# GpSimd's x sums of the first phase cut from 1024 to 512 columns and reordered

### Which function is being tuned?

```python
x: (16, 1024, 32, 32) f32;  Wt, Wp, Wg: (512, 1024);  Wz: (1024, 512)

t = jnp.einsum('oc,bchw->bohw', Wt, x)
p = jnp.einsum('oc,bchw->bohw', Wp, x)
g = jnp.einsum('oc,bchw->bohw', Wg, x)
# tf, pf, gf: t, p, g flattened per image; a = alphas, o = 0, 1, 2
att = jnp.einsum('bkn,bn->bk', p_taylor, gf)      # p_taylor[:, o] = a[o] * pf ** o
y   = jnp.einsum('bk,bkn->bn', att, t_taylor)     # t_taylor[:, o] = a[o] * tf ** o
z   = jnp.einsum('oc,bchw->bohw', Wz, y)
mu  = jnp.mean(z, axis=(1, 2, 3), keepdims=True)
var = jnp.mean((z - mu) ** 2, axis=(1, 2, 3), keepdims=True)
return (z - mu) * jax.lax.rsqrt(var + EPS) * gn_w + gn_b + x
```

### What does the change do?

GpSimd's sums of x blocks are issued as 16 instructions of one chunk (128x512) per image in place of 8 of two chunks (128x1024). The first two kinds alternate for each chunk (R11 chunk, RT chunk, next chunk), the last two run through the four chunks each. Each instruction waits for the split of its own chunk in place of the split of a pair, and the counts that ScalarE and the load queue wait for follow: ScalarE's rounding of chunk k now waits for the sum of that chunk and not for the pair's. Elements, operations and buffers are the same.

```diff
@@ load_b
-                sp.wait_ge(b_summed, 8 * (b - 1) + 8)
+                sp.wait_ge(b_summed, 16 * (b - 1) + 16)
@@ b_split (ScalarE)
                 elif j == 1:
-                    act.wait_ge(b_summed, 8 * b + 2 * (k // 2) + 2)
+                    act.wait_ge(b_summed, 16 * b + 2 * k + 2)
                 elif j == 3:
-                    act.wait_ge(b_summed, 8 * b + 5 + k // 2)
+                    act.wait_ge(b_summed, 16 * b + 8 + k + 1)
                 elif j == 4:
-                    act.wait_ge(b_summed, 8 * b + 2 * (k // 2) + 1)
+                    act.wait_ge(b_summed, 16 * b + 2 * k + 1)
                 else:
-                    act.wait_ge(b_summed, 8 * b + 7 + k // 2)
+                    act.wait_ge(b_summed, 16 * b + 12 + k + 1)
@@ GpSimd
-            def b_sum(dst, in0, in1, c, op):
-                d, i0, i1 = (flat_t[:, 4 * buf + 2 * c:4 * buf + 2 * c + 2, :] for buf in (dst, in0, in1))
+            def b_sum(dst, in0, in1, k, op):
+                d, i0, i1 = (flat_t[:, 4 * buf + k, :] for buf in (dst, in0, in1))
                 nc.gpsimd.tensor_tensor(d, i0, i1, op).then_inc(b_summed, 1)
             def b_sums(b):
-                for c in range(2):
-                    if isinstance(b, int) and c == 0:
+                for k in range(KB):
+                    if isinstance(b, int) and k < 2:
                         pool.wait_ge(b12_early, 16)
                     else:
                         pool.wait_ge(b_landed[R12], 16 * b + 16)
-                    pool.wait_ge(b_lo_ready, KB * STAGES * b + 2 * c + 2)
-                    b_sum(R11, R12, R11, c, ALU.subtract)
-                    if isinstance(b, int) and c == 0:
+                    pool.wait_ge(b_lo_ready, KB * STAGES * b + k + 1)
+                    b_sum(R11, R12, R11, k, ALU.subtract)
+                    if isinstance(b, int) and k < 2:
                         pool.wait_ge(b22_early, 16)
                     else:
                         pool.wait_ge(b_landed[R22], 16 * b + 16)
-                    pool.wait_ge(b_summed, 8 * b + 2 * c + 1)
-                    b_sum(RT, R22, R11, c, ALU.subtract)
+                    pool.wait_ge(b_summed, 16 * b + 2 * k + 1)
+                    b_sum(RT, R22, R11, k, ALU.subtract)
...
-                for c in range(2):
-                    pool.wait_ge(b_summed, 8 * b + 4)
-                    b_sum(R12, R22, R12, c, ALU.subtract)
-                for c in range(2):
+                for k in range(KB):
+                    pool.wait_ge(b_summed, 16 * b + 8)
+                    b_sum(R12, R22, R12, k, ALU.subtract)
+                for k in range(KB):
                     pool.wait_ge(b_landed[R21], 16 * b + 16)
-                    pool.wait_ge(b_lo_ready, KB * (STAGES * b + 1) + 2 * c + 2)
-                    b_sum(RT, R21, RT, c, ALU.subtract)
+                    pool.wait_ge(b_lo_ready, KB * (STAGES * b + 1) + k + 1)
+                    b_sum(RT, R21, RT, k, ALU.subtract)
```

### What does the profiler show before the change?

The page is one execution under the profiler, slowest core; times in us unless marked ns, Lnnn a source line. Parts: engine busy times, 40 slices in busy tenths (PEclk is TensorE's granted clock), DMA queues, the critical chain, the costliest instruction groups (busy, mean ns, idle before and its releaser), DMA issues.

```text
span 2721.8 us, 33927 instructions
## 1 busy us (share of the span) xinstructions
PE 2584.7 (95%) x11202; PEld 2123.0 (78%) x11202; DVE 1979.6 (73%) x2789; ACT 878.1 (32%) x1295; POOL 570.6 (21%) x274
## 2 busy tenths in 40 slices
PE   6999999999999999999999999999999999999995
PEld 5778777777877777778888777877787778777784
DVE  8776677777666777776677767776777667776868
ACT  4222222222222222223432443334333433244333
POOL 4321223333212333320110111011100111011102
PEclk8999999999999999999999999999999999999998
DMA  4111111111111111112333443335333443244334
GB/s 155 47 47 62 63 46 62 46 46 46 62 62 47 61 53 49 48 50 93 140 116 104 168 172 130 122 135 181 139 122 124 178 163 124 102 170 170 126 133 159
DMA packets 111385, 280.56 MB, mean 103 GB/s; under 512 B 7840, under 2 KB 7840, under 8 KB 111264
## 3 DMA queue, kind: packets, MB, share of 16 engines
q1 hardware_dynamic: 93984, 216.04, 23.4%
q10 hardware_dynamic: 17280, 62.92, 5.8%
HBM read 211.82 MB, written 67.11 MB: 102 GB/s over the span
## 4 chain that ended last, share of the span: by engine, by line
PE 68%; DVE 13%; issue 10%; ACT 5%; ACTq 1%; DVEq 0%; POOL 0%; POOLq 0%
PE bank_b L355 12%; PE bank_a L355 12%; PE bank_a L356 11%; PE bank_b L356 11%; PE bank_a L357 11%; PE bank_b L357 11%; ACT fin L671 3%; DVE flat_t L810 3%; DVE split_b L792 3%; DVE fin L1008 2%; DVE flat_t L798 1%; DVE y_lo L924 1%; ACTq L676 1%; DVE x_lo L909 1%; ACT x_hi L611 1%
## 5 line engine op out<-in xcount | busy, mean ns | idle before, releaser
L792 DVE TENSOR_TENSOR split_b<-flat_t,split_b 128x512 fp32r<-128x512 f32 x448 | 442.2, 993 | 351.1 <-ACT split_b L535 350.9
L535 ACT CAST split_b<-flat_t 128x512 fp32r<-128x512 f32 x448 | 279.5, 625 | 902.7 <-PE bank_a L357 429.5
L1188 POOL TENSOR_TENSOR flat_t<-flat_t 128x1024 f32<-128x1024 f32 x128 | 349.0, 2736 | 867.0 <-DVE split_b L792 862.7
L355 PE MATMUL bank_b<-split_b,split_a 128*128 128x512 f32 x768 | 301.3, 392 | 28.9 <-DVE split_b L792 28.8
L355 PE MATMUL bank_a<-split_b,split_a 128*128 128x512 f32 x768 | 302.3, 394 | 21.9 <-DVE split_b L792 21.5
L356 PE MATMUL bank_a<-split_b,split_a 128*128 128x512 f32 x768 | 301.1, 392 | 0.0
L357 PE MATMUL bank_a<-split_b,split_a 128*128 128x512 f32 x768 | 301.0, 392 | 0.0
L356 PE MATMUL bank_b<-split_b,split_a 128*128 128x512 f32 x768 | 300.0, 391 | 0.0
L357 PE MATMUL bank_b<-split_b,split_a 128*128 128x512 f32 x768 | 300.0, 391 | 0.0
L1222 POOL TENSOR_TENSOR y_raw<-y_raw 128x1024 f32<-128x1024 f32 x64 | 185.1, 2892 | 297.8 <-DVE y_raw L917 269.1
L924 DVE TENSOR_TENSOR y_lo<-y_raw,y_hi 128x512 fp32r<-128x512 f32 x218 | 181.6, 857 | 88.0 <-ACT y_hi L651 88.0
(11 more groups left out here) (119 smaller groups left out, 5019.6 us busy)
## 6 DMA issues: line engine op xcount, KB each, us to landing
x_raw<-in_x_dram SPq DMA_DIRECT2D x132, 512.0 KB, 3.7
flat_t<-in_x_dram SPq DMA_DIRECT2D x61, 1024.0 KB, 4.9
fin<-in_x_dram SPq DMA_DIRECT2D x120, 512.0 KB, 5.9
out_dram<-fin ACTq DMA_DIRECT2D x116, 512.0 KB, 4.4
flat_t<-in_x_dram SPq DMA_DIRECT2D x4, 512.0 KB, 9.8
flat_t<-in_wpg_t_dram SPq DMA_DIRECT2D x4, 512.0 KB, 10.6
z_sb<-in_wt_t_dram SPq DMA_DIRECT2D x4, 512.0 KB, 4.9
z_sb<-in_wz_t_dram SPq DMA_DIRECT2D x4, 512.0 KB, 6.3
```

Of the source, the lines that this page charges most:

```text
L355: nc.tensor.matmul(bank, hi_w, hi_x, start=first, stop=False, skip_group_check=resumed)
L535: nc.scalar.copy(b_hi[:, k, :], flat_t[:, 4 * B_FROM[j] + k, :]).then_inc(b_hi_ready, 1)
L792: nc.vector.tensor_tensor(b_lo[:, k, :], flat_t[:, 4 * B_FROM[j] + k, :], b_hi[:, k, :].bitcast(FP32), ALU.subtract).then_inc(b_lo_ready, 1)
L1188: nc.gpsimd.tensor_tensor(d, i0, i1, op).then_inc(b_summed, 1)
```

### How long did it take before?

| | before |
|---|---|
| time, median of 3 | 2722.09 us |
| profiled execution: own time / span | 2723.58 us / 2721.8 us |
| TensorE matmul busy | 2584.7 us (95%) |
| VectorE busy | 1979.6 us (73%) |
| ScalarE busy | 878.1 us (32%) |
| GpSimd busy | 570.6 us (21%) |
| GpSimd's x sums (L1188), 128 of 128x1024 | 349.0 us, mean 2736 ns |
| mean granted clock of TensorE | 0.977 |

### Faster or slower?

The edit saved 1.0% of the run time.

| | before | after |
|---|---|---|
| time, median of 5 | 2722.09 us (2716.85 to 2723.83) | 2693.27 us (2690.51 to 2695.69) |
| ratio, 95% interval | | 0.9898, 0.9885 to 0.9912 |
| profiled execution: own time / span | 2723.58 / 2721.8 us | 2695.69 / 2693.8 us |
| first matmul of the second phase starts | 1284.0 us | 1253.3 us |
| GpSimd's x sums (L1188) | 128, 349.0 us | 256, 417.3 us |

Waits of TensorE after the change (PE: matmuls, PEld: weight loads) from 100 to 1230 us: in all, times, longest, in us. The rows answer to the earlier trace rows.

A forecast was written before the change was run, and what follows sets the result against it. TensorE was taken to pace the first phase, and only its waits to count: 2722.1 - 29.6 = 2692.5 us. Likeliest 2693 us, range 2686 to 2713 us.

The forecast's parts named there:

- The wait that ended last: At the split of stage 1's third chunk, VectorE ends last, not ScalarE's wait for GpSimd.
- One VectorE instruction per GpSimd instruction: Three VectorE SBUF instructions, 2.83 to 2.89 us each, each last about one GpSimd sum of 2.72 us.
- The three instructions: VectorE's three SBUF instructions in a row during GpSimd's sums: about 4.5 us in place of 8.6 us.
- The wait is gone with room to spare: TensorE's 2.0 us wait for stage 1's third chunk vanishes, as VectorE's three instructions end 4 us earlier.
- The way to a slower kernel that the prediction named: Sums slow stage 0's splits too; a second wait of about 1 us per image, about 2737 us; slower 0.07.
- GpSimd's work: GpSimd's total work on the sums stays the same: 2 x 1.29 = 2.59 us against 2.72 us.
- GpSimd's start one chunk earlier: GpSimd starts its sums one chunk earlier and its total work stays the same, so no later sum is late.
- What an image lost beside the wait: First phase, per image: 78.4 us against 76.1 us of matmuls, less 2.0 us; left as it is.

### Why was the prediction right?

**Main cause.** In the first phase TensorE waited once per image, in 15 images, for VectorE's split of one x chunk (the third of stage 1; the split forms the low part that the matmuls multiply), 2.0 us each, 29.6 us in all. The split was late because it and the two product sums ahead of it ran beside GpSimd's 128x1024 sums and took 2.83 to 2.89 us each; the same instructions take 0.68 us when GpSimd is idle. The change halved GpSimd's instructions, VectorE's fell to 1.77 us, and the waits went. Runs show that this is the cause and not only beside it. With the sums cut in two and nothing else changed (order, start and waits for pairs as before) the kernel took 2687.9 us. With the long sums kept, but those of R12 held back until stage 1 was split, the three VectorE instructions took 0.68 us each and the kernel 2688.5 us. With only the sums of the first two kinds short and the others long, the three took 2.88 us again, a wait of 1.0 us per image stayed, and the kernel took 2706.2 us. The kernel before took 2721.2 us beside these runs.

**The wait that ended last.** The prediction took VectorE, and not ScalarE's 3.3 us wait for GpSimd in the same place, as what ends TensorE's wait. Right: in the run with the sums only cut, ScalarE waited for GpSimd for 101.3 us in place of 49.3 us, and TensorE for nothing.

**One VectorE instruction per GpSimd instruction.** Predicted, from durations that were about equal (2.72 and 2.85 us). The measured pair after the change fits: 1.67 us per GpSimd instruction, 1.77 us per VectorE instruction with both inputs in SBUF. That the two engines take turns is read from these equal durations; the traces do not show the turns themselves. Instructions that read one input from PSUM (`add_bank`, L798) keep 0.68 us in every run, also while GpSimd is busy:

```profile
L798 DVE SCALAR_TENSOR_TENSOR flat_t<-bank_a,flat_t x144: 674/685/687, 108.4 to 1213.3; 128x512 f32<-128x512 f32 x144
L810 DVE SCALAR_TENSOR_TENSOR flat_t<-flat_t x176: 676/687/2890, 100.3 to 1224.5; 128x512 f32<-128x512 f32 x176
```

These are the groups of the kernel before, 100 to 1230 us (min/median/max ns): the one with an input in PSUM never exceeds 687 ns, the one with both in SBUF reaches 2890 ns. The Trainium skill, page "SBUF — State Buffer", section "Who interferes with whom", says that a VectorE instruction with two SBUF inputs contends with a GpSimd instruction that reads SBUF, that one with at most one SBUF input, outside the 2-port performance modes, does not, and that the port pair they share is an exclusive lock. The rows agree (687 ns against 2890 ns, and 2.88 or 1.77 us by the length of GpSimd's instruction).

**Terms that were mis-sized.** The mechanism was right, but that the time was met within 1 us is luck: the errors offset each other.
- The three instructions were put at 4.5 us and took 5.3 us (1.78 + 1.77 + 1.77): the estimate used GpSimd's 1.29 us alone plus 0.2 us, while the two engines slow each other, and GpSimd's instruction took 1.67 us.
- "The wait is gone with room to spare" holds for the third chunk (split done at 732.11 us, 2.3 us before its matmul). The fourth chunk behind it then became the last one: images were 76.45 us apart, where the two kernels without any wait show 76.16 us, so 0.29 us per image or about 4 us were left.
- The way to a slower kernel that the prediction named was that the sums slow the splits of stage 0 as well and a second wait of about 1 us joins the old one. A second wait came, of 0.4 to 0.5 us at the fourth chunk of stage 1, but in place of the old one. Of the splits of stage 0 the last two took 1.77 us each, where before they took 2.88 and 0.68 us.
- GpSimd's work was said to stay the same; it rose from 349.0 to 417.3 us, off the path that sets the end.
- GpSimd's start one chunk earlier was counted as harmless. Together with the alternation and the waits for single chunks, from which no run separates it, it is a small loss with short sums: the kernel with the sums only cut reached the second phase at 1248.0 us, the changed one at 1253.3 us. In the latter, five of VectorE's last six SBUF instructions ahead of stage 1 took 1.77 us, in the former four of them, and VectorE came to the critical product sums 1.1 us later. Whole times point the same way (2687.9 and 2693.3 us), but their ratios to the kernel before, 0.9876 and 0.9898, have intervals that overlap.
- What an image lost beside the wait (78.4 us against 76.1 us of matmuls, less the 2.0 us) was said to stay, and it hung on the wait. In the kernel before, the first matmul behind the wait started 2.36 us after the one ahead of it and the next 0.33 us later, in place of 0.227 us each: 2.24 us lost by a wait of 2.0 us. In the two runs without any wait of TensorE (sums only cut, or R12's sums held back), images are 76.16 us apart, 2.27 us less than the 78.43 us of before; over the phase that is about 4 us more than the wait alone.
- Beside this, two of the 15 images took 1.6 us more than the others before, and the granted clock was low behind their wait. In the one looked at closely, matmuls started 0.43 us apart in place of 0.23 us.

TensorE's timeline of the kernel before around the wait in an image at full clock:

```profile
671.04 0.39 PE L357 MATMUL bank_b<-split_b,split_a 128*128 128x512 f32 x1
673.40 0.50 PE L355 MATMUL bank_b<-split_b,split_a 128*128 128x512 f32 x1 [1.97 <-DVE split_b L792]
673.73 0.39 PE L356 MATMUL bank_b<-split_b,split_a 128*128 128x512 f32 x1
```

The windows of the kernel before show the low clock (us, busy times with counts, granted clock, DMA share, GB/s); both follow a 2.0 us wait:

```profile
751.90:755.00 3.10, 3.10 (x8) 2.43 (x9) 3.10 (x8) 0.00 (x0) 1.31 (x1) 0.50 0.00 0
673.40:676.50 3.10, 3.10 (x14) 2.55 (x15) 3.10 (x8) 0.03 (x1) 1.25 (x1) 1.00 0.00 0
```

In the first stretch the clock is 0.50, the level of 1.2 GHz, with 8 matmuls; in the second it is 1.00 with 14. After the change no such stretch shows between the images' starts (all 76.4 to 76.5 us apart).

**The sum.** In the two traces the first phase is 30.7 us shorter (1284.0 to 1253.3 us) and the second 2.7 us longer (1437.8 to 1440.5 us). The 14 distances between images give the first figure: 14 times 1.98 us (78.43 to 76.45 us) and twice 1.6 us are 30.9 us. The change doesn't touch the second phase; the mean granted clock there is 0.97 before and 0.96 after, and its matmuls are busy for 3.0 us more (1351.5 and 1354.5 us). The 2.7 us are less than executions of one kernel differ by (2717.6 to 2723.8 us of the kernel before), and why the clock differs was not looked into.

### What carries over to other kernels?

Before an instruction of VectorE on the critical path is blamed for its length, compare it with the same instruction while GpSimd is idle; if it is as long as GpSimd's instruction beside it, the remedy is on GpSimd: shorter pieces, or a later start for the sums that nobody needs yet. Either one gave all of the gain here, and it did not matter that ScalarE waited longer or that GpSimd's busy time rose by a fifth. When work is both cut and started earlier, try the cut alone too: the earlier start and the alternation put GpSimd beside more of VectorE's work here, and the first phase was about 5 us longer than with the cut alone.

### What was not expected of the hardware?

Both engines pay: a 128x512 subtraction of GpSimd takes 1.29 us alone and 1.67 us in a run beside VectorE, and the VectorE instruction 1.77 us in place of 0.68 us. The same wait of 2.0 us was followed by a granted clock of 0.50 in one image and by 1.00 in the image before it, so a short wait on TensorE may cost more than itself, or not.
